# First attention layer: probabilities turned in two row halves, in pairs of heads

### What is the reference?

```python
def _L0_xattn_ref(q, k, v, Wq, bq, Wk, bk, Wv, bv, Wo, bo):
    HEADS = 16
    ...
    qh = (q @ Wq + bq).reshape(B, LQ, HEADS, D_K).transpose(0, 2, 1, 3)
    kh = (k @ Wk + bk).reshape(B, LKV, HEADS, D_K).transpose(0, 2, 1, 3)
    vh = (v @ Wv + bv).reshape(B, LKV, HEADS, D_K).transpose(0, 2, 1, 3)
    scores = jnp.einsum('bhqd,bhkd->bhqk', qh, kh) * scale
    attn = jax.nn.softmax(scores, axis=-1)
    out = jnp.einsum('bhqk,bhkd->bhqd', attn, vh)
    return out.transpose(0, 2, 1, 3).reshape(B, LQ, D_MODEL) @ Wo + bo
...
x = x + jnp.tanh(g_xattn[0]) * _L0_xattn_ref(_layernorm(x), ctx_512, ctx_512, ...)
x = x + jnp.tanh(g_ffn[0]) * _L0_ffn_ref(_layernorm(x), ...)   # 32 steps of a gated state
x = x + jnp.tanh(g_xattn[1]) * _L1_xattn_ref(_layernorm(x), ctx_512, ...)
x = x + jnp.tanh(g_ffn[1]) * _L1_ffn_ref(_layernorm(x), ...)   # 64 experts, top 8
```

### Which lines change?

In the first layer alone, the probabilities of two heads are transposed together, in two row halves of the array: queries 0 to 63 go to one bank and queries 64 to 111 to the other. A pair takes 12 transposes of 64 or 48 columns in place of 6 of 112, and four copies of a group become 384 or 288 wide in place of 336; VectorE makes the copy of the first pair's lower half, ScalarE the other three. One pair stands in front of the scores of the next group and the other straight behind them, and the other work of the slots stands behind the second pair (that of the group's first slot before the first pair). The orders on ScalarE and VectorE change with it. ORDER_A stays.

```diff
--- before.py
+++ after.py
@@ -437,7 +437,7 @@
     LEAD = 4
     RING = 8
     PT_RING = 16
-    DVE_KEEPS = (3, )
+    UPPER, LOWER = slice(0, P // 2), slice(P // 2, NQ)
 
     def head(n):
         return 8 * (n // 8) + 2 * (n % 4) + n // 4 % 2
@@ -445,18 +445,6 @@
     def loads(j, par):
 
         return (j - par) * 8 + 16
-
-    def kept_by_dve(n):
-
-        return n % 4 in DVE_KEEPS
-
-    def kept(i, n):
-
-        if n < 0:
-            i, n = i - 1, H + n
-        mine = sum(kept_by_dve(m) for m in range(n))
-        each = len(DVE_KEEPS) * NT
-        return each * i + mine, (H - each) * i + n - mine
 
     def place(name):
         return [x for _, _, x, _ in uses.order].index(name)
@@ -512,9 +500,9 @@
 
         def wait_kept(eng, i, n):
 
-            by_dve, by_act = kept(i, n)
-            wait(eng, kept_dve, by_dve)
-            wait(eng, kept_act, by_act)
+            groups = NT * i + n // 4
+            wait(eng, kept_dve, groups + (n % 4 > 0))
+            wait(eng, kept_act, 3 * groups + (n % 4 > 0))
 
         def freed(eng, j, name):
 
@@ -588,13 +576,18 @@
                         pe.matmul(s_bank[r][:NQ, :NK], qT[par][rows, g // 2, g % 2, :], kT[par][rows, g // 2, :],
                                   start=True, stop=True).then_inc(scored, 1)
 
-                def turn(i, n):
-                    wait_kept(pe, i, n - 1)
-                    pe.wait_ge(exped, H * i + n + 1)
+                def turn_pair(i, n):
+
+                    wait_kept(pe, i, n)
+                    pe.wait_ge(exped, H * i + n + 2)
                     for c in range(KC):
-                        mm = pe.transpose(pt_bank[n % 2][:, c * NQ:(c + 1) * NQ],
-                                          prob[:, n % RING, c * P:(c + 1) * P], ident[:NQ, :NQ])
-                    mm.then_inc(turned, 1)
+                        for m in range(2):
+                            for b, part in ((1, LOWER), (0, UPPER)):
+                                size = part.stop - part.start
+                                at = (m * KC + c) * size
+                                mm = pe.transpose(pt_bank[b][:, at:at + size], prob[part, (n + m) % RING, c * P:(c + 1) * P], ident[part, part])
+                                if c == KC - 1 and m == 1:
+                                    mm.then_inc(turned, 1)
 
                 def lane(name, n):
 
@@ -715,13 +708,11 @@
                 def body(i, par, first, last):
                     for g in range(NT):
                         n = 4 * g
-                        turn(i, n)
-                        turn(i, n + 1)
                         uses.run(hooks, i, n, par, first, last)
+                        turn_pair(i, n)
                         next_scores(i, par, g, last)
+                        turn_pair(i, n + 2)
                         uses.run(hooks, i, n + 1, par, first, last)
-                        turn(i, n + 2)
-                        turn(i, n + 3)
                         uses.run(hooks, i, n + 2, par, first, last)
                         uses.run(hooks, i, n + 3, par, first, last)
 
@@ -751,6 +742,13 @@
                 eng.wait_ge(lane_full[lane], n + 1)
                 return lane_bank[lane]
 
+            def turned_part(i, n, b):
+
+                at = n % PT_RING
+                size = (UPPER, LOWER)[b].stop - (UPPER, LOWER)[b].start
+                return (pT[:, at:at + 2, :].rearrange("p m (c q) -> p m c q", c=KC)[:, :, :, (UPPER, LOWER)[b]],
+                        pt_bank[b][:, :2 * KC * size].rearrange("p (m c q) -> p m c q", m=2, c=KC))
+
             def room_in_pT(eng, i, n):
 
                 wait(eng, lane_full["dve"], uses.out(i - 1, f"va{n // 8}"))
@@ -762,14 +760,16 @@
                     act.wait_ge(maxed, H * i + n + 1)
                     if n == 0:
                         wait(act, inverted, NV * (i - 1))
-                    wait(act, turned, H * i + n + 1 - RING)
+                    wait(act, turned, H * i + n - n % 2 + 2 - RING)
                     nc.scalar.activation(prob[:, n % RING, :NK], s_bank[r][:NQ, :NK], ACT.Exp, bias=nmax[:, r:r + 1],
                                          accum_out=rsum[:, par, h:h + 1]).then_inc(exped, 1)
 
-                def keep_turned(i, n):
-                    act.wait_ge(turned, H * i + n + 1)
+                def keep_turned(i, n, b):
+
+                    act.wait_ge(turned, H * i + n + 2 - b)
                     room_in_pT(act, i, n)
-                    nc.scalar.copy(pT[:, n % PT_RING, :], pt_bank[n % 2][:, :KC * NQ]).then_inc(kept_act, 1)
+                    to, of = turned_part(i, n, b)
+                    nc.scalar.copy(to, of).then_inc(kept_act, 1)
 
                 def keep_lnT(p, par, n):
                     misc = full(act, "act", n)
@@ -820,15 +820,15 @@
                 def body(i, par, first, last):
                     for g in range(NT):
                         n = 4 * g
-                        keep_turned(i, n)
                         uses.run(hooks, i, n, par, first, last)
-                        keep_turned(i, n + 1)
+                        keep_turned(i, n, 0)
+                        keep_turned(i, n + 2, 1)
+                        keep_turned(i, n + 2, 0)
+                        next_exponentials(i, par, n, last)
                         uses.run(hooks, i, n + 1, par, first, last)
-                        next_exponentials(i, par, n, last)
-                        keep_turned(i, n + 2)
                         next_exponentials(i, par, n + 1, last)
+                        next_exponentials(i, par, n + 2, last)
                         uses.run(hooks, i, n + 2, par, first, last)
-                        next_exponentials(i, par, n + 2, last)
                         next_exponentials(i, par, n + 3, last)
                         uses.run(hooks, i, n + 3, par, first, last)
 
@@ -843,10 +843,12 @@
                     dve.wait_ge(scored, H * i + n + 1)
                     nc.vector.tensor_reduce(nmax[:, r:r + 1], s_bank[r][:NQ, :NK], AX, ALU.max, negate=True).then_inc(maxed, 1)
 
-                def keep_turned(i, n):
-                    dve.wait_ge(turned, H * i + n + 1)
+                def keep_turned(i, n, b):
+
+                    dve.wait_ge(turned, H * i + n + 2 - b)
                     room_in_pT(dve, i, n)
-                    nc.vector.tensor_copy(pT[:, n % PT_RING, :], pt_bank[n % 2][:, :KC * NQ]).then_inc(kept_dve, 1)
+                    to, of = turned_part(i, n, b)
+                    nc.vector.tensor_copy(to, of).then_inc(kept_dve, 1)
 
                 def inverse(i, par, v):
 
@@ -987,17 +989,12 @@
                         n = 4 * g
                         uses.run(hooks, i, n, par, first, last)
                         parts(i, n, par, first, last)
-                        next_maximum(i, par, n, last)
-                        next_maximum(i, par, n + 1, last)
-                        uses.run(hooks, i, n + 1, par, first, last)
-                        parts(i, n + 1, par, first, last)
-                        keep_turned(i, n + 3)
-                        next_maximum(i, par, n + 2, last)
-                        next_maximum(i, par, n + 3, last)
-                        uses.run(hooks, i, n + 2, par, first, last)
-                        parts(i, n + 2, par, first, last)
-                        uses.run(hooks, i, n + 3, par, first, last)
-                        parts(i, n + 3, par, first, last)
+                        keep_turned(i, n, 1)
+                        for m in range(4):
+                            next_maximum(i, par, n + m, last)
+                        for m in range(1, 4):
+                            uses.run(hooks, i, n + m, par, first, last)
+                            parts(i, n + m, par, first, last)
 
                 for i in range(NB):
                     body(i, i % 2, i == 0, i == NB - 1)
```

### What does the profiler show before the change?

The page is one execution under the profiler, slowest core; times in us unless marked ns, Lnnn a source line. Parts: engine busy times, 40 slices in busy tenths (PEclk is TensorE's granted clock), DMA queues, the critical chain, the costliest instruction groups (busy, mean ns, idle before and its releaser), DMA issues. The chain is left out here.

```text
span 2413.2 us, 62831 instructions
## 1 busy us (share of the span) xinstructions
PE 2325.0 (96%) x19918; PEld 1793.5 (74%) x19919; DVE 1545.2 (64%) x4805; ACT 1543.3 (64%) x4682; POOL 757.2 (31%) x1087
## 2 busy tenths in 40 slices
PE   7999999999999799999999999999999969999986
PEld 5787787877877466767677667676766759999975
DVE  4777777777776356666666666666666654444447
ACT  2777777777776356656666665665666637787770
POOL 2000000000000013423433433342343347777771
PEclk8999999999999999999999999999999989999998
DMA  5111111111110501111111111111111077777779
GB/s 164 37 48 48 38 48 45 45 48 38 48 46 13 168 12 54 54 36 45 54 48 34 54 52 29 54 54 30 51 54 42 29 208 225 230 229 229 216 271 378
DMA packets 156447, 217.46 MB, mean 90 GB/s; under 512 B 25273, under 2 KB 120555, under 8 KB 156179
## 3 DMA queue, kind: packets, MB, share of 16 engines
q1 hardware_dynamic: 125474, 147.26, 20.7%
q0 software_dynamic: 26544, 60.21, 7.5%
q10 hardware_dynamic: 4160, 6.55, 0.7%
HBM read 121.88 MB, written 100.42 MB: 92 GB/s over the span
## 5 line engine op out<-in xcount | busy, mean ns | idle before, releaser
L766 ACT ACTIVATE prob<-bank,nmax 112x375 f32<-112x375 f32 x512 | 291.8, 579 | 83.1 <-DVE nmax L844 79.1
L1456 ACT ACTIVATE wup<-bank,nmax 112x375 f32<-112x375 f32 x512 | 294.4, 585 | 67.7 <-DVE nmax L1560 66.4
L844 DVE TENSOR_REDUCE nmax<-bank 112x1 f32<-112x375 f32 x512 | 254.9, 540 | 68.1 <-PE bank L588 68.1
L1560 DVE TENSOR_REDUCE nmax<-bank 112x1 f32<-112x375 f32 x512 | 255.6, 541 | 29.9 <-PE bank L1257 28.7
L1884 POOL DMA_INDIRECT expert_rows<-rows,ids x248 | 237.3, 957 | 78.6 <-issue 55.6
L1462 ACT COPY pT<-bank 128x336 f32<-128x336 f32 x512 | 201.2, 450 | 58.3 <-PE bank L1264 54.2
L1020 POOL TENSOR_TENSOR stats<-stats,neg_half 112x1 f32<-112x1 f32 x64 | 35.2, 549 | 616.2 <-DVE stats L874 612.2
L1320 PE MATMUL bank<-wup,wk 128*128 128x375 f32 x512 | 207.7, 499 | 4.4 <-DVE wup L1633 3.5
L595 PE MATMUL bank<-ident,prob 112*128 112x112 f32 x1536 | 199.6, 263 | 6.6 <-ACT prob L766 1.3
L1264 PEld LDWEIGHTS bank<-ident,wup 112*128 112x128 f32 x1536 | 163.1, 142 | 56.7 <-issue 34.7
L1849 POOL TENSOR_TENSOR stats<-stats,neg_half 112x1 f32<-112x1 f32 x64 | 35.7, 558 | 538.2 <-DVE stats L1591 536.2
(11 more groups left out here) (293 smaller groups left out, 5228.3 us busy)
## 6 DMA issues: line engine op xcount, KB each, us to landing
xr<-expert_rows SPq DMA_DIRECT2D x274, 129.0 KB
wup<-expert_results SPq DMA_DIRECT2D x14, 1024.0 KB, 18.1
wdn<-expert_results SPq DMA_DIRECT2D x14, 1024.0 KB, 20.5
wdn<-in_L_ffn_W_down_dram SPq DMA_DIRECT2D x8, 1024.0 KB, 12.1
expert_rows<-nowhere SPq DMA_DIRECT2D x56, 129.0 KB, 2.8
x_and_h_in<-stage SPq DMA_DIRECT2D x32, 224.0 KB, 2.4
xt<-x_and_h_in SPq DMA_DIRECT2D x32, 224.0 KB, 3.7
context_turned<-ctxT SPq DMA_DIRECT2D x32, 187.5 KB, 2.2
```

Source lines behind the costliest of these rows:

```text
L766: nc.scalar.activation(prob[:, n % RING, :NK], s_bank[r][:NQ, :NK], ACT.Exp, bias=nmax[:, r:r + 1], accum_out=rsum[:, par, h:h + 1]).then_ ...
L844: nc.vector.tensor_reduce(nmax[:, r:r + 1], s_bank[r][:NQ, :NK], AX, ALU.max, negate=True).then_inc(maxed, 1)
L1456: nc.scalar.activation(prob[:, n % RING, :NK], s_bank[r][:NQ, :NK], ACT.Exp, bias=nmax[:, r:r + 1], accum_out=rsum[:, par, n:n + 1]).then_ ...
L1560: nc.vector.tensor_reduce(nmax[:, r:r + 1], s_bank[r][:NQ, :NK], AX, ALU.max, negate=True).then_inc(maxed, 1)
```

### How long did it take before?

| what | value |
|---|---|
| median of 3 runs | 2414.81 us (2414.45 to 2418.47) |
| span of the profiled execution | 2413.2 us |
| PE busy, whole span | 2325.0 us (96%) |
| DVE busy | 1545.2 us (64%) |
| ACT busy | 1543.3 us (64%) |
| 400 to 700 us (first layer): PE, DVE, ACT busy | 298.33, 225.30, 224.70 us |
| granted TensorE clock in that stretch | 1.00 |

### What was expected?

TensorE was taken to set the pace, busy 298.33 of 300 us. New waits less savings, (4.0 - 1.95) x 32 = 65 us, added to 2414.8 gave 2480 us, range 2430 to 2525.

### Did it help?

Change in run time: +5.6%.

| what | before | after |
|---|---|---|
| median | 2415.92 us (4 runs) | 2553.38 us (2549.04 to 2554.13, 4 runs) |
| ratio to before | | 1.0565, 95% interval 1.055 to 1.058 |
| span of the profiled execution | 2413.2 us | 2547.3 us |
| PE, DVE, ACT busy, whole span | 2325.0, 1545.2, 1543.3 us | 2360.3, 1542.6, 1553.5 us |

A forecast was written before the change was run, and what follows sets the result against it.

The forecast's parts named there:

- the sum: First layer's steady stretch: 4.05 us of new waits a sequence against 1.7 to 2.2 saved, net 65 us over 32.
- Saved by the halves: Eight pairs a sequence: twelve half transposes take 0.36 us against 0.57 for six, saving 1.7 us, perhaps 2.2.
- New waits: TensorE in the first layer: the new order adds 4.05 us of waits a sequence.
- after r0: Between first small transpose and gate's matmuls in its bank: TensorE waits about 1.5 us for ScalarE's copies and exponential.
- after r1: At the second small transpose: the same shape of wait costs 0.65 us.
- behind the transposed second norm: Before the matmuls that read the transposed second norm through a ScalarE copy: about 0.6 us of wait.
- ahead of k1 and the first gate: Over k1 and the first gate: 0.4 us of new wait.
- where VectorE copies a lower half late: Where VectorE copies a lower half only after context or norm work: 0.9 us of wait.
- The rival: Copies and exponentials come early, waits fall into slack; 2.0 us x 32 saved less few tenths, about 2360 us; faster 0.11.

### Why was the prediction right in direction and wrong in size?

The forecast was 2480 us, within 2430 to 2525; measured were 2553.38. It had the direction and the mechanism, new waits of TensorE that outweigh what the halves save, but put the loss at 65 us where it was 137.

**The main cause, forecast and shown.** The change puts work that shares a bank back to back on TensorE and lets ScalarE and VectorE, which work in program order, empty that bank only after other copies and exponentials. TensorE then waits. In the changed kernel it is idle 1.32 us ahead of the gate that follows the small transpose r0, and 0.43, 0.53, 0.41 and 0.44 us at four more places in each of 32 sequences. With the row halves undone and the new order kept (six transposes of 112 columns for two heads), the kernel took 2561 us, as slow as with them; with only ScalarE's copies of r0 and r1 moved forward it took 2488.9, 64 us of the 137 back. With the work of each group's second slot ahead of the second pair, on TensorE and ScalarE, and two more ScalarE copies earlier (k0, h_in) it took 2463.0. So the order is the cause, and the halves are not: they gain 8 us. The last 46 us over the kernel before were not taken apart by a run.

**The step that failed is the sum, by three terms.** The forecast set new waits of 4.05 us a sequence (4.0 where it takes the difference) against 1.95 saved, about 2.1 net; the traces show about 4.15. Of the 2.05 us between them the saving makes 0.85, the waits 0.65 and the clock 0.55.

1. *Saved by the halves: forecast 1.95, measured 1.1 us a sequence.* The forecast put twelve half transposes at 0.36 us, which saves 1.7 us a sequence by its own figures, and took the middle between this and 2.2, for which it gave no reason. They take 0.51 to 0.52: the eight pairs of one sequence held TensorE 5.23 us before and 4.13 after, from each run's start to the start of what follows. Of this 1.1 us, 0.34 was a wait for VectorE's copy in the middle of one pair of the kernel before, which went with the new order and not with the halves:

```profile
512.97 0.30 PEld L595 LDWEIGHTS bank<-ident,prob 112*128 112x128 f32 x3 [0.34 <-DVE pT L849]
```

The forecast had read the overlap of row groups from the scores' weight loads. Overlap is there: in blocks of extra transposes behind the first layer, halves of one row group ran 65 ns apart and the two halves in turn 32 ns apart. That gives 0.39 us, close to the 0.36; the other 0.13 us arises inside the kernel, and what makes it was not taken apart. A half of 48 columns cost the same 65 ns as one of 64. The Trainium skill says in "TensorE: Matmul & The Clock Gate", Part 3, What overlaps and what doesn't, that weight loads overlap with running matmuls only where the row group differs; the 65 against 32 ns agree. In "TensorEngine Tiling (Array Packing)", Instruction Overhead, the Trainium skill says not to take a tiling factor from a dimension that is already small, since each matmul has an overhead of about 60 cycles. That 48 columns cost as much as 64 agrees in kind, but the 65 ns measured are more than those 60 cycles, an estimated 25 ns at 2.4 GHz.

2. *New waits: forecast 4.05, measured about 4.7 us.* Place by place (the time from a start to the next, less the same in the kernel before): 1.47 us after r0 (forecast 1.5), 0.60 after r1 (0.65), 0.69 behind the transposed second norm (0.6), 0.18 and 0.25 ahead of k1 and the first gate (0.4), 0.48 and 0.51 where VectorE copies a lower half late (0.9). These places, 4.18 us together, stood in the forecast, each within 0.1 us, although it took 0.42 us for each of ScalarE's copies from a row that has 447 ns. About 0.5 us did not stand there: k0, k1 and each of the three gates, which follow a pair or a wait, take 0.07 to 0.15 us more.

3. *The clock: forecast nothing, measured 0.55 us.* In the changed kernel the gate's matmuls right after the 1.32 us wait ran with the granted clock down, at 1.2 GHz in place of 2.4, in every third sequence; 492 to 496 us shows 0.57. Ahead of this gate the wait is 1.32 us each time, and the first four matmuls take 1.20 us with the clock down and 0.70 without (the lines with a wait of 0.43 are the next gate, after r1):

```profile
410.15 1.20 PE L681 MATMUL bank<-x1T,wcT 128*128 128x112 f32 x4 [1.32 <-ACT rT L789]
...
492.07 1.20 PE L681 MATMUL bank<-x1T,wcT 128*128 128x112 f32 x4 [1.32 <-ACT rT L789]
...
500.44 0.70 PE L681 MATMUL bank<-x1T,wiT 128*128 128x112 f32 x4 [0.43 <-ACT rT L789]
...
520.44 0.70 PE L681 MATMUL bank<-x1T,wcT 128*128 128x112 f32 x4 [1.32 <-ACT rT L789]
...
527.20 0.70 PE L681 MATMUL bank<-x1T,wiT 128*128 128x112 f32 x4 [0.43 <-ACT rT L789]
```

Three sequences take 492.07 - 410.15 = 81.92 us from one such gate to the next, 27.31 each, and an undisturbed one 527.20 - 500.44 = 26.76. In 32 sequences that is 17 us. Among the kernels that compute the layer it showed only with both parts of the change together: with full rows and the same waits the clock stayed at 1.00 over 400 to 700 us, and so it did with the halves and the wait after r0 cut from 1.3 to 0.3 us. Why it falls is open.

A sequence took 23.17 us before. 23.17 - 1.1 + 4.7 + 0.55 = 27.3 us, what the steady stretch has; the difference times 32 is 132 of the 137 us. It also tells why undoing the halves cost only 8 us: with full rows in the new order a sequence takes 559.06 - 531.42 = 27.64 us, 0.9 more than an undisturbed one with halves, but the halves lose 0.55 of that gain to the clock; (0.9 - 0.55) x 32 is 11 us, near the 8.

**The rival** was that copies and exponentials come early enough for the waits to fall into slack. There was none: TensorE had been busy 298.33 of 300 us. After the change it waited 19.3 us of 300 for the copies of r0 and r1, 9.4 for VectorE's copies of lower halves and 5.8 for the copy of the transposed second norm.

### What carries over to other kernels?

Where engines run in program order and share a bank, price a new order by walking it: for each bank, from the end of the matmul that fills it, through everything that the emptying engine has to do first, to the next matmul that wants it. This walk gave each of the large waits here to within 0.1 us, from single durations of the trace before. Work on the bounding engine can be the cover for another engine's copy: with six transposes gone from behind r0, and ScalarE late to copy it, TensorE lost 1.47 us a sequence there, more than all the halves saved. And removing one such wait uncovers the next (2553 to 2505 to 2463 us here, as the second slot's and then the third slot's work was put earlier, with new waits named each time), so check all pieces of a lane, not the one that the profile names first.

### What did the runs show of the hardware?

- Transposes of float32 in row halves do overlap: 66 ns apart alone for rows 0 to 63, 32 ns with the halves in turn at a granted clock of 1.00, 17 ns with four groups of 32 rows. A half of 48 columns costs as much as one of 64, 65 against 66 ns. Twelve of them in the kernel took 0.52 us, 43 ns each.
- The granted clock fell to 0.5 for part of a block of 96 half transposes although TensorE had no idle time in it, and in the changed kernel in every third sequence; with full-height transposes and TensorE idle for more of the time (262.70 of 300 us busy against 264.45), with waits of up to 1.4 us, it stayed at 1.00. Idle time alone did not bring it down there.
